# Cross-attention and routed feed-forward: masks loaded first, first queries in halves, statistics between the first maxima

**Profiler page.** How to read it: one execution, slowest core, us unless ns; L and a number is a source line. 1 busy time by engine, 2 the same in 40 slices (tenths; PEclk the granted TensorE clock), 3 DMA queues, 4 the chain that set the end, 5 groups by cost and what they waited for, 6 DMA issues and landing times.

```text
span 206.4 us, 4552 instructions
## 1 busy us (share of the span) xinstructions
PE 165.8 (80%) x1299; PEld 119.0 (58%) x1299; DVE 131.2 (64%) x461; ACT 79.3 (38%) x138; POOL 102.7 (50%) x132
## 2 busy tenths in 40 slices
PE   1377999999998999994489769599999999998000
PEld 0144473263533524422389769499999999998000
DVE  0899784578678984687888855835555556553055
ACT  2124187376626664673055273122333233232000
POOL 3732900000100387678627757777776887654200
PEclk9998599999999999999559999969999999999655
DMA  6999999997000001111221123324343211100198
GB/s 183 285 429 425 423 413 382 311 327 206 0 5 0 13 26 34 34 44 37 52 53 36 50 59 94 76 73 107 93 113 97 68 50 32 30 2 4 12 357 241
DMA packets 19096, 27.21 MB, mean 132 GB/s; under 512 B 2732, under 2 KB 14385, under 8 KB 18048
## 3 DMA queue, kind: packets, MB, share of 16 engines
q1 hardware_dynamic: 16224, 22.67, 33.3%
q0 software_dynamic: 2272, 3.75, 5.6%
q10 hardware_dynamic: 576, 0.50, 1.1%
HBM read 10.89 MB, written 16.95 MB: 135 GB/s over the span
## 4 chain that ended last, share of the span: by engine, by line
PE 55%; DVE 21%; DMA 8%; issue 6%; ACT 4%; DVEq 2%; POOL 1%; SPq 1%; POOLq 0%; ACTq 0%
PE ps L860 13%; PE ps L871 13%; PE ps L799 7%; PE ps L783 6%; PE ps L754 6%; DMA exT<-pairs 3%; PE ps L778 3%; ACT exT L557 2%; DMA x_sb<-in_x 2%; DVE st L1021 2%; PE ps L819 2%; DVEq L1251 2%; PE ps L853 2%; PE ps L726 1%; DMA slots<-rows,slot 1%
## 5 line engine op out<-in xcount | busy, mean ns | idle before, releaser
L415 POOL DMA_INDIRECT slots<-rows,slot x32 | 32.3, 1009 | 30.0 <-issue 24.7
L442 POOL DMA_INDIRECT pairs<-yg,xg x39 | 38.0, 974 | 16.2 <-issue 8.2
L860 PE MATMUL ps<-xgT,w_now 128*128 128x128 f32 x312 | 43.4, 285 | 2.6 <-DVE xgT L1245 2.5
L871 PE MATMUL ps<-w_sb,hT 128*128 x312 | 42.4, 280 | 1.5 <-DVE yg L1260 1.5
L611 ACT ACTIVATE hT<-ps 128x512 f32<-128x512 f32 x39 | 23.3, 597 | 52.8 <-PE ps L860 51.5
L860 PEld LDWEIGHTS ps<-xgT,w_now 128*128 128x128 f32 x312 | 39.9, 201 | 3.2 <-issue 3.1
L871 PEld LDWEIGHTS ps<-w_sb,hT 128*128 128x128 f32 x312 | 38.8, 195 | 1.9 <-issue 1.8
L1084 DVE TENSOR_REDUCE mx<-ps 128x8 f32<-128x616 f32 x32 | 24.6, 796 | 11.1 <-PE ps L754 10.4
L1254 DVE COPY w_now<-w_sb 128x512 f32 x39 | 20.3, 520 | 16.8 <-issue 14.7
L557 ACT ACTIVATE exT<-ps 103x1024 f32<-103x1024 f32 (+1 forms) x24 | 23.9, 1022 | 11.0 <-PE ps L783 11.0
L1260 DVE TENSOR_SCALAR yg<-ps,xg 128x128 f32<-128x128 f32 x39 | 13.6, 348 | 18.1 <-PE ps L871 17.5
(11 more groups left out here) (145 smaller groups left out, 197.0 us busy)
## 6 DMA issues: line engine op xcount, KB each, us to landing
slots<-w_sb SPq DMA_DIRECT2D x8, 1105.0 KB, 18.1
xg<-slots SPq DMA_DIRECT2D x39, 65.0 KB, 1.9
pairs<-w_sb SPq DMA_DIRECT2D x4, 512.0 KB, 7.7
w_sb<-in_w SPq DMA_DIRECT2D x1, 2048.0 KB, 28.8
exT<-pairs SPq DMA_DIRECT2D x3, 512.0 KB, 5.1
x_sb<-in_x SPq DMA_DIRECT2D x4, 256.0 KB, 7.4
out<-xn_sb SPq DMA_DIRECT2D x3, 256.0 KB, 2.9
pairs<-yg,xg POOLq DMA_INDIRECT x39, 2.3
```

Source lines behind the costliest of these rows:

```text
L415: pool.indirect_dma_start(slots, bass.IndirectOffsetOnAxis(ap=slot[k][:, t, c:c + 1], axis=0), (rows1, rows2)[c][k][:, t, :], None, bounds ...
L442: pool.indirect_dma_start(pairs, bass.IndirectOffsetOnAxis(ap=xg[:, i % XR, D + 1:D + 2].bitcast(U32), axis=0), yg[:, i % YR, :], None, bo ...
L860: m = pe.matmul(o[:, P * c:P * (c + 1)], w1_now[:, i % 2, P * c:P * (c + 1)], xgT[:, i % 2, :], start=True, stop=True)
L871: m = pe.matmul(o[:, 0:D], hT[:, i % 2, P * c:P * (c + 1)], w2_sb[:, bass.ds(e[i] + P * c, D)], start=c == 0, stop=c == FC - 1)
```

**Old kernel.**

- time, median of 3 (lowest, highest): 210.29 us (209.15, 212.13)
- profiled execution: time, span: 208.29 us, 206.4 us
- TensorE, VectorE, ScalarE, GpSimd busy: 80%, 64%, 38%, 50% of the span
- mean granted TensorE clock: 0.917 of full speed
- chain that ended last, by engine: TensorE 55%, VectorE 21%, DMA 8%, ScalarE 4%
- issue to landing of the two mask loads: 5.9 and 7.2 us, issued at 1.78 and 2.27 us
- statistics of one batch on VectorE: 0.87 us of four, then 0.38 us of four

**Computes.**

```python
x = x + attn(layernorm(x), ctx, ctx, mask)
#   q = ln(x) @ Wq + bq; k = ctx @ Wk + bk; v = ctx @ Wv + bv
#   scores = q k^T / sqrt(8), masked keys at -inf; softmax; @ v; @ Wo + bo
x = x + ffn(layernorm(x))
#   logits = x @ router_w + router_b; probs = softmax; top 2
#   h = gelu(x @ w1[e]); y = h @ w2[e]; out = sum of gate * y, and gate of the ninth * x
```

**Patch.**

- ScalarE's queue issues the two mask loads ahead of the two packs of weights.
- The norm of batch 0 moves from VectorE to ScalarE, in two halves of two tiles. Its transposes, their copy, the query projection and its copy also go by halves, each half in its own PSUM bank.
- VectorE takes up the masks right behind the first statistics, and makes the keys behind the first refinement. The statistics of batches 1, 2 and 3, the refinement of these three and the copy of the first values stand later, between the maxima of batch 0.
- GpSimd makes the padding rows behind the copies of the context.

```diff
 # ScalarE
+            act.dma_start(mask8[:, :], mask.rearrange("b k -> (b k)").partition_broadcast(P)).then_inc(mask_in, 16)
+            act.dma_start(mask3[:, :], maskrep).then_inc(mask_in, 16)
             act.dma_start(a_sb[:, :], apack).then_inc(a_in, 16)
             act.dma_start(w_sb[:, :], wpack).then_inc(w_in, 16)
-            act.dma_start(mask8[:, :], mask.rearrange("b k -> (b k)").partition_broadcast(P)).then_inc(mask_in, 16)
-            act.dma_start(mask3[:, :], maskrep).then_inc(mask_in, 16)
...
+            def norm_half(h):
+                act.wait_ge(shift1_ready, 1)
+                for t in (2 * h, 2 * h + 1):
+                    i = act.activation(xn_sb[:, D * t:D * (t + 1)], x_sb[:, D * t:D * (t + 1)], ACT.Identity,
+                                       bias=shift1[:, t:t + 1], scale=rstd1[:, t:t + 1])
+                i.then_inc(xn_ready, 1)
+
+            def xnT_half(h):
+                src = wait_full(act, f"xh {h}")
+                done(act.copy(xnT[:, 2 * P * h:2 * P * (h + 1)], src[:, 0:2 * P]), f"xh {h}")
+
+            def q_half(h):
+                src = wait_full(act, f"qh {h}")
+                act.wait_ge(bqs_ready, 1)
+                done(act.activation(qT[:, 0, 2 * P * h:2 * P * (h + 1)], src[:, 0:2 * P], ACT.Identity,
+                                    bias=bqs_sb[:, 0:1], scale=QSCALE), f"qh {h}")
...
             seeds1(0, TT, 1)
             scale_bq()
-            xnT_out(0)
-            q_out(0)
+            norm_half(0)
+            norm_half(1)
+            xnT_half(0)
+            xnT_half(1)
+            q_half(0)
+            q_half(1)
             seeds1(TT, NT, B)
             norm1(1)
 # TensorE
+            def fill_xn_half(h):
+                o = begin(f"xh {h}")
+                pe.wait_ge(const_in, 16)
+                pe.wait_ge(xn_ready, h + 1)
+                for t in range(2):
+                    at = 2 * h + t
+                    i = pe.transpose(o[:, P * t:P * (t + 1)], xn_sb[:, at * D:(at + 1) * D], ident)
+                filled(i, f"xh {h}")
+
+            def fill_q_half(h):
+                o = begin(f"qh {h}")
+                pe.wait_ge(w_in, 16)
+                wait_used(pe, f"xh {h}")
+                filled(pe.matmul(o[:, 0:2 * P], wq_sb, xnT[:, 2 * P * h:2 * P * (h + 1)], start=True, stop=True),
+                       f"qh {h}")
...
             def max_scores(b, k):
+                if b == 0 and k % TT == 0:
+                    wait_used(pe, f"qh {k // TT}")
+                elif k == 0:
+                    wait_used(pe, f"q {b}")
                 if k == 0:
-                    wait_used(pe, f"q {b}")
                     pe.wait_ge(kbd_ready, b + 1)
...
             fill_k()
-            fill_xn(0)
-            fill_q(0)
+            fill_xn_half(0)
+            fill_xn_half(1)
+            fill_q_half(0)
+            fill_q_half(1)
             fill_v(0)
             max_scores(0, 0)
 # GpSimd
             clear()
-            padding()
             spread_bv()
             ctx_by_head()
+            padding()
             den_weights()
             stage_k(0)
 # VectorE
             stats1(0)
+            valid_keys()
             refine1(0, 1, 1, 1)
-            norm0()
-            stats1(1)
-            valid_keys()
-            stats1(2)
             take_k()
             mean_keys()
-            stats1(3)
-            spread_v(0)
-            refine1(1, B, B, 2)
+            stats1(1)
             top_scores(0, 0)
             top_scores(0, 1)
+            spread_v(0)
+            stats1(2)
             top_scores(0, 2)
             take_bo()
             top_scores(0, 3)
+            stats1(3)
+            refine1(1, B, B, 2)
             top_scores(0, 4)
             top_scores(0, 5)
             top_scores(0, 6)
```

More of the change, by code:

```diff
@@ L90 @@
      "s 1 2 1", "rk 0", "d 3 2", "s 2 0 1", "o 1", "d 3 6", "x2n 1", "s 3 0 0", "s 3 1 0", "av 3", "rk 2"] + [f"y {i}" for i in range(1, NJ, 2)],
-    ["q 0", "bo", "d 0 5", "v 1", "d 1 1", "s 0 0 1", "d 1 4", "d 1 5", "d 1 6", "s 1 0 0", "q 3",
+    ["qh 0", "bo", "d 0 5", "v 1", "d 1 1", "s 0 0 1", "d 1 4", "d 1 5", "d 1 6", "s 1 0 0", "q 3",
      "s 1 1 1", "lg 0", "s 1 2 1", "d 3 2", "s 2 0 1", "d 3 4", "d 3 5", "d 3 6", "lg 1", "rk 1",
      "s 3 1 1", "o 2"] + [f"xt {i}" for i in range(0, NJ, 2)],
-    ["xn 0", "v 0", "d 0 5", "d 1 1", "s 0 0 1", "d 1 4", "d 1 5", "d 1 6", "s 1 0 0", "s 1 1 0",
+    ["xh 0", "v 0", "d 0 5", "d 1 1", "s 0 0 1", "d 1 4", "d 1 5", "d 1 6", "s 1 0 0", "s 1 1 0",
      "s 1 1 1", "den 1", "d 3 4", "d 3 5", "d 3 7", "s 3 0 1", "s 3 1 1"] + [f"xt {i}" for i in range(1, NJ, 2)],
[1 row of a table removed]
[1 row of a table added]
      "s 1 2 0", "d 2 6", "d 3 0", "m 2", "s 2 0 0", "s 2 1 0", "s 2 2 0", "d 3 7", "m 3", "s 3 0 1",
      "s 3 2 0", "x2n 2", "o 3", "x2n 3"],
[1 row of a table removed]
[1 row of a table added]
      "d 3 0", "s 2 0 0", "s 2 1 0", "s 2 2 0", "av 2", "s 3 2 0", "lg 3", "rk 3"],
@@ L102 @@
 KINDS = {"d": (2 * TT,), "s": (NR, 2)}
+FIRST = {"xn": 1, "q": 1}
 def nth(name):
     kind, *at = name.split()
-    n = int(at[0]) if at else 0
+    n = int(at[0]) - FIRST.get(kind, 0) if at else 0
     for size, i in zip(KINDS.get(kind, ()), at[1:]):
@@ L248, in build @@
         xn_ready = sem("xn_ready")
-        kinds = ("k", "xn", "q", "v", "bo", "d", "m", "s", "av", "den", "o", "x2n", "lg", "rk", "xt", "h", "y")
+        kinds = ("k", "xn", "q", "v", "bo", "d", "m", "s", "av", "den", "o", "x2n", "lg", "rk", "xt", "h", "y",
+                 "xh", "qh")
         full = {k: sem(f"full_{k}") for k in kinds}
@@ L532, in xnT_out @@
                 src = wait_full(act, f"xn {b}")
-                if b:
-                    wait_full(act, f"q {b - 1}")
+                wait_full(act, f"q {b - 1}" if b > 1 else "qh 1")
                 done(act.copy(xnT[:, :], src), f"xn {b}")
@@ L538, in q_out @@
                 src = wait_full(act, f"q {b}")
-                if b == 0:
-                    act.wait_ge(bqs_ready, 1)
                 if b == 3:
@@ L710, in fill_k @@
                                  stop=True), "k")
+            def fill_xn_half(h):
[12 more added lines that the diff above has]
+                       f"qh {h}")
             def fill_xn(b):
                 o = begin(f"xn {b}")
-                if b == 0:
-                    pe.wait_ge(const_in, 16)
-                pe.wait_ge(xn_ready, b + 1)
+                pe.wait_ge(xn_ready, b + 2)
                 for t in range(TT):
@@ L722, in fill_q @@
                 o = begin(f"q {b}")
-                if b == 0:
-                    pe.wait_ge(w_in, 16)
                 wait_used(pe, f"xn {b}")
@@ L1038, in refine @@
                                          ALU.mult).then_inc(ready, 1)
[L1040 to L1045, removed]
             def valid_keys():
```

**Effect.** Change in run time: +4.9%.

The change makes the kernel slower: 219.54 us median of ten runs (217.67 to 220.83), against 209.72 us of the kernel before (ten runs, 207.96 to 213.22). The ratio is 1.049, 95% interval 1.0437 to 1.0543. A few executions of a kernel take some per cent longer than its others; the ratios and intervals leave them out.

What follows compares the result with a forecast made beforehand. The prediction took a VectorE chain to bound the start, then TensorE. First maximum at 15.3 us plus 7.7 put batch 1's norm at 23.0 and its transposes about 3.2 us late, nearly all reaching the end: 213.0 us, range 209.2 to 216.5.

Steps and rivals of the forecast that it cites:

- What delays and by which way: TensorE's fixed order: batch 1's norm starts at 23.0 us, its transposes about 3.2 us later than before; nearly all reaches the end.
- First maximum near 15.3 us, 2.5 earlier: VectorE's start: with early masks, keys and queries, then the 1.91 us value projection, maxima start near 15.3 us, not 17.81.
- From the first maximum to the norm 7.7 us: VectorE ahead of batch 1's norm: maxima 3.0 us, PSUM copies 1.2, batch 2 statistics 1.3, batch 3 statistics with refinement 2.2.
- Keys ready near 11 us, four earlier: Start of batch 0: with the masks there at about 6 us, keys are ready near 11 us, not 14.98.
- Queries at 12.5 to 13.5 us: Start of batch 0: queries gain less than keys, as their norm waits for the mask work, then runs on ScalarE in halves.
- The way to the other side: TensorE's half-clock stretch falls on idle time, later work runs at full clock: some 3 us back, time near 209.5 us.

**Why the prediction was wrong.**

It forecast a small loss, 213.0 us with a range up to 216.5; the time was 219.54, a loss of 9.8 us and not of 3. The steps that failed are the start of the first maximum, put 4.7 us too early, and the small steps in front of the norm of batch 1, put 2.4 us too short.

The main cause of the measured outcome is the place of the statistics of batches 2 and 3 on VectorE. The norm of batch 1 needs the statistics of all batches, and TensorE's fixed list has its transposes ahead of the last maxima of batch 0. With the statistics between the maxima, TensorE stood 7.01 us waiting for that norm. That order put alone into the kernel before cost 5.6 us (215.48 us, ratio 1.026, 1.0187 to 1.0334); taken alone out of the changed kernel it gave 6.3 us (213.21 us). The second cause is an addition of 4 columns on VectorE, epsilon to the variances of batch 0, that took 3.11 us behind GpSimd's copy and memset: moved away from them, with the statistics early, it gave 2.4 us (210.84 us). The rest, 1.0 to 1.6 us, was not isolated in the changed kernel; the norm on ScalarE and the queries in halves were not run alone either.

Step by step:

- **What delays and by which way: right.** The prediction said that the norm of batch 1 would hold up the transposes, TensorE would wait and then have the same work left, and that nearly all would reach the end. The transposes started 10.7 us late. The transposes of batch 0's maxima, where the old and new lists run together again, started 10.5 us late, and the time was 9.8 us longer.
- **First maximum near 15.3 us, 2.5 earlier: wrong, it started at 20.04, 2.2 later.** This is the larger miss, 4.7 us, and it has two terms. The first is the mask work, which starts the chain: the forecast had the masks there at about 6 us, where the old first statistics end (6.19). VectorE took them up at 8.36, 2.2 us later. The loads had taken 5.9 and 7.2 us to land in the kernel before, and the mask work waits for both. Issued at 0.75 and 1.20 us they could be expected at 6.7 and 8.4; they landed at 5.6 and 8.3. The late x (7.1 in place of 4.9 us) alone would have held the mask work as long, to 8.40. The second term is the addition of epsilon, taken at its usual 0.17 us, where it took 3.11. With those 5.1 us the sum would have come out near 20.4.
- **From the first maximum to the norm 7.7 us: mis-sized, it was 10.5.** The terms for maxima, copies and statistics stood about right (0.4 us short in all). Missing were 2.4 us in three small steps of the refinement (0.57, 1.19 and 1.19 us in place of 0.17 each) under GpSimd's work. With GpSimd made to wait for the refinement and epsilon moved, the kernel took 216.22 us and these steps 0.17 each.
- **Keys ready near 11 us, four earlier: wrong, they were ready at 15.77,** against 14.98 before. In VectorE's list the keys stand behind the first refinement, so they bear the same two delays.
- **Queries at 12.5 to 13.5 us: wrong, they were ready at 18.42,** against 13.80 before. The chain itself got shorter: from the end of the first shift to the end of the query copy it took 6.2 us before (7.61 to 13.80) and 4.8 after (13.59 to 18.42). The first shift was 6.0 us late, by the same two delays and by the mask work that now stands ahead of it.
- **The way to the other side came about in part, but mis-sized.** It was that the half-clock stretch would fall on idle TensorE and give 3 us back. The stretch of the low granted clock (0.50 of full speed) did fall mostly on idle TensorE. These windows show it, the first two of the kernel after, the last of the kernel before, with TensorE's busy time first and the granted clock third from the end:

```profile
25.20:32.32 7.12, 0.11 (x2) 0.03 (x1) 6.05 (x16) 2.16 (x6) 5.27 (x8) 0.53 1.01 417
32.32:35.86 3.54, 3.54 (x14) 1.87 (x15) 1.07 (x2) 0.59 (x1) 0.00 (x0) 0.50 1.03 377
...
18.50:25.80 7.30, 7.13 (x28) 3.37 (x29) 5.70 (x10) 1.66 (x4) 5.45 (x8) 0.53 1.02 424
```

TensorE worked at half clock for about 3.5 us in place of about 7, and its busy time in the whole span fell by 1.9 us (165.8 to 163.9). But most of that was saved ahead of the wait: the last twelve matmuls of the maxima before the transposes took 3.00 us before and 1.70 after (0.79 and 0.91), and TensorE then only waited the longer for the norm. From the transposes of batch 1 to those of batch 0's maxima it took 5.63 us in place of 5.82, so about 0.2 us reached the end.

Why was x late? In the changed kernel the two mask loads were the first of ScalarE's queue. The load of x for batch 0 was the first of SyncE's, issued at 0.72 and 0.73 us in the two kernels. The windows of the kernel after show the traffic:

```profile
3.00:4.00 1.00, 0.00 (x0) 0.00 (x0) 0.00 (x0) 0.00 (x0) 0.00 (x0) 1.00 0.56 126
4.00:5.00 1.00, 0.00 (x0) 0.00 (x0) 0.00 (x0) 0.00 (x0) 0.00 (x0) 1.00 0.70 210
```

With the masks behind (the changed kernel with the load order undone) the same windows are

```profile
3.00:4.00 1.00, 0.00 (x0) 0.00 (x0) 0.00 (x0) 0.00 (x0) 0.00 (x0) 1.00 0.98 325
4.00:5.00 1.00, 0.54 (x1) 0.50 (x2) 0.13 (x1) 0.00 (x0) 0.53 (x2) 1.00 1.06 410
...
6.00:7.00 1.00, 0.00 (x0) 0.00 (x0) 0.16 (x3) 0.59 (x3) 0.63 (x1) 1.00 0.12 36
```

The last two columns are the share of the DMA engines and GB/s. Where the mask loads go first, the rate is low from 3 us on (126 GB/s); where they go last, it is high then and low from 6 to 7 us (36 GB/s), with the mask loads still under way (they landed at 8.2 and 10.1 us). Together they are only 40 KB, in 256 rows of 308 and 12 bytes. That the load order makes x late is shown by both runs that moved it: x was there at 4.87 us with the mask loads put last in the changed kernel, and at 7.17 us with them put first in the old one. What it is about these loads that does it wasn't tried. The Trainium skill, page "DMA: Bandwidth & Descriptors", section "Specifications", says that transfers under 512 bytes don't reach the full rate, as the engine then reads, modifies and writes. The rows here are below that, but the share of the DMA engines is low too in the two slow windows (0.56 and 0.12), and no run here changed the length of the rows, so none shows that this is the reason.

**What to carry to other kernels.**

Before work is moved into a gap, follow each piece to its consumer, and then to the place that the consumer has in the other engines' fixed lists: here 2.5 us of statistics for later batches stood in the way of a product that TensorE could not pass by. When work waits for several loads, take the one that lands last: here the second mask load, at 8.3 us and not at 6. A small load put in front of a queue isn't free because it is small: look at the rate in the window in which it moves, and at who else waits there. When the start of VectorE's work is shifted, lay its timeline over GpSimd's again, since steps of 0.17 us can grow to as long as GpSimd's operation, or as two of them in a row (3.11 us here).

**What the runs showed of the hardware.**

- **VectorE's wait for GpSimd is shown as busy time, not as idle.** The same 128x4 addition shows 0.17 us alone and 3.11 us behind a GpSimd copy and a memset that followed each other without a gap; so VectorE's busy sum rose from 131.2 to 135.5 us with four instructions fewer. A group's mean hides it; the smallest and largest of one line show it.
- **What is held up depends on the operation.** Under GpSimd's copy and additions, steps with two SBUF inputs lasted until GpSimd was done (1.12, 1.18 and 1.19 us). Under its memset they did not (0.16 us), but the addition with one input and an immediate did (from 8.49 to 10.18 us, 1.69 us, under the memset from 8.18 to 10.11 us). The statistics and the maxima showed their usual times beside GpSimd's additions (0.86 and 0.80 us). The Trainium skill, page "SBUF — State Buffer", section "Who interferes with whom", states this as a rule: two SBUF inputs contend only with a GpSimd instruction that reads SBUF, an operation in a mode that uses two ports contends with any, and the one that comes second waits for the whole of the first. The trace agrees, with these numbers, but for the last point: the addition of 3.11 us started under the copy (9.62 to 10.83 us) and lasted through the memset that followed it (10.77 to 12.70 us) as well.
- **The first load of one queue came 2.2 us later because of what stood first in another queue** (7.1 in place of 4.9 us).
